# Layer-norm roots of a feed-forward on GpSimd: two instructions in place of four, epsilon and the sign of the mean on VectorE

## The diff under test

GpSimd keeps the power and one multiplication.

Before, GpSimd ran an addition of epsilon, a subtraction for the minus sign of the mean, the power to -0.5, and the multiplication for the bias, with semaphores between them. After, VectorE, once it has mean and variance, adds epsilon to the variances and turns the sign of the means in place; GpSimd runs the power and the multiplication. The tiles `zero` and `eps` and two semaphores go away, and with them two memsets; the counts of `made` move by one. The plan of the feed-forward takes 0.9 in place of 1.5 for a root, lets its norm be placed 0.3 in place of 0.7 after it, and takes 0.45 in place of 0.3 for the last part of a `stat`. Nothing changes in the attention.

```diff
-    COST = {"stat": (0.4, 0.45, 0.3), "choose": (0.4, 0.55), "table": (0.05,), "shift": (0.3,),
+    COST = {"stat": (0.4, 0.45, 0.45), "choose": (0.4, 0.55), "table": (0.05,), "shift": (0.3,),
...
                 pool.append(("root", *job[1:]))
-                pool_t += 1.5
-                norms.append((pool_t + 0.7, ("norm", *job[1:])))
+                pool_t += 0.9
+                norms.append((pool_t + 0.3, ("norm", *job[1:])))
...
-        zero = sb("f_zero", [P, B])
-        eps = sb("f_eps", [P, B])
...
             def root(which, q):
                 k = ROOT[which, q]
                 pool.wait_ge(s["stat"], k + 1)
-                r, minus = rstd[:, k % 4], bias[:, k % 4]
-                pool.tensor_tensor(r, mv[:, k % 4, :, 1], eps[:], ALU.add).then_inc(s["eps"], 1)
-                pool.tensor_tensor(minus, zero[:], mv[:, k % 4, :, 0], ALU.subtract).then_inc(s["minus"], 1)
-                pool.wait_ge(s["eps"], 2 * k + 1)
-                pool.tensor_tensor(r, r, neg_half[:], ALU.pow).then_inc(s["eps"], 1)
-                pool.wait_ge(s["eps"], 2 * k + 2)
-                pool.wait_ge(s["minus"], k + 1)
-                pool.tensor_tensor(minus, minus, r, ALU.mult).then_inc(s["root"], 1)
+                r = rstd[:, k % 4]
+                pool.tensor_tensor(r, mv[:, k % 4, :, 1], neg_half[:], ALU.pow).then_inc(s["pow"], 1)
+                pool.wait_ge(s["pow"], k + 1)
+                pool.tensor_tensor(bias[:, k % 4], mv[:, k % 4, :, 0], r, ALU.mult).then_inc(s["root"], 1)
...
                     for b in range(B):
                         last = dve.bn_aggr(mv[:, k % 4, b], stats[:, k % 4, b])
-                    last.then_inc(s["stat"], 1)
+                    link(last)
+                    dve.tensor_scalar(mv[:, k % 4, :, 1], mv[:, k % 4, :, 1], EPS, None, ALU.add)
+                    dve.tensor_scalar(mv[:, k % 4, :, 0], mv[:, k % 4, :, 0], -1.0, None, ALU.mult).then_inc(s["stat"], 1)
```

More of the change, by code:

```diff
@@ L1118, in feed_forward @@
         EXPERT = psum[0:1, 3, 2 * E - P:2 * E]
-        names = """const made wh wl taps_in taps_a taps_v taps_d taps_p stat eps root xn lgc sm ex mask rank idx tb tab
-                   turned t x xd g sg m twice a ah al d y link sum1 lags conv silu sum3 more zero minus norm""".split()
+        names = """const made wh wl taps_in taps_a taps_v taps_d taps_p stat pow root xn lgc sm ex mask rank idx tb tab
+                   turned t x xd g sg m twice a ah al d y link sum1 lags conv silu sum3 more norm""".split()
         s = {n: sem("f_" + n) for n in names}
@@ L1264, in _ @@
                 gate_up_rows(i)
-            sp.wait_ge(s["made"], 7)
+            sp.wait_ge(s["made"], 6)
             load_rows(1)
@@ L1301, in _ @@
         def _(pool):
-            pool.memset(eps[:], EPS).then_inc(s["made"], 1)
             pool.memset(neg_half[:], -0.5).then_inc(s["made"], 1)
@@ L1306, in _ @@
             for i, lo in enumerate((0, 64)):
-                pool.wait_ge(s["made"], 4 + i)
+                pool.wait_ge(s["made"], 3 + i)
                 pool.memset(ysh[lo:lo + 16].rearrange("p a b e -> p (a b e)"), 0.0).then_inc(s["made"], 1)
-            pool.wait_ge(s["made"], 6)
+            pool.wait_ge(s["made"], 5)
             pool.memset(warm[:], 0.0).then_inc(s["made"], 1)
@@ L1313, in _ @@
             pool.memset(tri, 1.0).then_inc(s["made"], 1)
-            pool.wait_ge(s["made"], 10)
+            pool.wait_ge(s["made"], 9)
             pool.affine_select(out=tri, in_=tri, compare_op=ALU.is_gt, fill=0.0, base=0, pattern=[[1, P]],
                                channel_multiplier=-1).then_inc(s["made"], 1)
-            pool.memset(zero[:], 0.0).then_inc(s["zero"], 1)
-            pool.wait_ge(s["zero"], 1)
-            pool.wait_ge(s["const"], 16)
             def root(which, q):
@@ L1456, in _ @@
             act.activation(tw[:, 0:2], tw[:, 0:2], ACT.Sigmoid).then_inc(s["taps_a"], 1)
-            act.wait_ge(s["made"], 11)
+            act.wait_ge(s["made"], 10)
             act.activation(before[:], tri, ACT.Copy).then_inc(s["taps_a"], 1)
```

## The program it belongs to

```python
x = x + attention(layernorm(x))
x = x + ffn(layernorm(x))          # 16 experts, top 6, and a shared expert
x = x + conv(layernorm(x))         # a long convolution along the first axis, then silu
x = x + ffn(layernorm(x))          # the same weights

def layernorm(x, eps=1e-05):
    m = mean(x, axis=-1); v = var(x, axis=-1)
    return (x - m) / sqrt(v + eps)
```

## The kernel as it stood

| what | value |
|---|---|
| time, median of 3 (lowest to highest) | 2105.03 us (2101.87 to 2110.35) |
| the profiled execution's own time | 2105.06 us |
| span of its trace | 2103.2 us |
| TensorE busy (matmuls) | 1874.7 us, 89% of the span |
| VectorE busy | 1453.5 us, 69% |
| ScalarE busy | 1180.9 us, 56% |
| GpSimd busy | 1117.4 us, 53% |
| scatters on GpSimd (L1350) | 384 issues, 378.9 us |
| gathers on GpSimd (L1365) | 384 issues, 379.0 us |

### Its profile

The page is one execution under the profiler, slowest core; times in us unless marked ns, Lnnn a source line. Parts: engine busy times, 40 slices in busy tenths (PEclk is TensorE's granted clock), DMA queues, the critical chain, the costliest instruction groups (busy, mean ns, idle before and its releaser), DMA issues. The chain is left out here.

```text
span 2103.2 us, 41493 instructions
## 1 busy us (share of the span) xinstructions
PE 1874.7 (89%) x10922; PEld 1308.2 (62%) x10922; DVE 1453.5 (69%) x3682; ACT 1180.9 (56%) x3164; POOL 1117.4 (53%) x1284
## 2 busy tenths in 40 slices
PE   5887999899975899999999999996999199999996
PEld 4434444444523677777777777775777177777775
DVE  4767788688784676555687687764877077868766
ACT  3565676576673665555566556553555055555553
POOL 1434455355593377666620463577636655656645
PEclk9797999899887799999999999998999599999998
DMA  3296796666433766777865786545867278788843
GB/s 112 39 220 143 211 224 127 212 138 111 91 50 94 232 193 191 238 227 220 217 163 143 205 220 190 165 157 166 215 173 227 108 188 232 223 226 243 218 122 106
DMA packets 458006, 367.08 MB, mean 175 GB/s; under 512 B 302144, under 2 KB 422528, under 8 KB 457088
## 3 DMA queue, kind: packets, MB, share of 16 engines
q1 hardware_dynamic: 420160, 262.15, 47.4%
q0 software_dynamic: 36864, 100.71, 15.3%
q10 hardware_dynamic: 768, 1.57, 0.5%
HBM read 215.11 MB, written 185.99 MB: 191 GB/s over the span
## 5 line engine op out<-in xcount | busy, mean ns | idle before, releaser
L1804 PE MATMUL ffn_psum<-w,xt 128*128 (+1 forms) x2152 | 737.8, 466 | 33.4 <-DVE xt L1572 19.8
L1833 PE MATMUL ffn_psum<-wd,ah 128*128 (+1 forms) x1806 | 524.0, 359 | 11.4 <-DVE al L1577 10.8
L1365 POOL DMA_INDIRECT rows<-ys,idx x384 | 379.0, 987 | 281.4 <-DMA rows<-ys,idx 100.7
L1804 PEld LDWEIGHTS ffn_psum<-w,xt 128*128 128x128 f32 x2152 | 369.5, 192 | 163.2 <-issue 48.5
L1833 PEld LDWEIGHTS ffn_psum<-wd,ah 128*128 128x128 f32 x1806 | 335.5, 191 | 124.7 <-issue 14.7
L471 DVE TENSOR_TENSOR a<-a 128x1024 f32<-128x1024 f32 (+2 forms) x304 | 328.5, 1106 | 95.4 <-ACT a L367 95.2
L1390 ACT ACTIVATE sg<-ffn_psum 128x176 f32<-128x176 f32 x602 | 189.9, 315 | 341.6 <-PE ffn_psum L1804 340.8
L1562 DVE TENSOR_TENSOR ac<-sg,ffn_psum 128x176 f32<-128x176 f32 x602 | 202.0, 336 | 258.5 <-ACT sg L1390 183.8
L1350 POOL DMA_INDIRECT xs<-xn,idx x288 | 286.8, 996 | 175.7 <-issue 75.2
L367 ACT ACTIVATE a<-attn_psum 128x1024 f32<-128x1024 f32 (+1 forms) x320 | 290.4, 942 | 132.2 <-PE attn_psum L691 131.8
L1833 PE MATMUL ffn_psum<-wd,al 128*128 (+1 forms) x1204 | 313.2, 282 | 0.0
(11 more groups left out here) (191 smaller groups left out, 2136.0 us busy)
## 6 DMA issues: line engine op xcount, KB each, us to landing
ys<-yo SPq DMA_DIRECT2D x474, 128.0 KB
xin<-xs SPq DMA_DIRECT2D x936, 64.0 KB
acc<-x SPq DMA_DIRECT2D x24, 512.0 KB, 4.8
qt<-by_head SPq DMA_DIRECT2D x42, 256.0 KB, 8.3
kt<-by_head SPq DMA_DIRECT2D x42, 256.0 KB, 8.7
xs<-x SPq DMA_DIRECT2D x3, 2944.0 KB, 20.7
by_head<-sq SPq DMA_DIRECT2D x14, 512.0 KB, 6.6
by_head<-cs SPq DMA_DIRECT2D x14, 512.0 KB, 7.8
```

The costliest lines, as they stand in the source:

```text
L1365: pool.indirect_dma_start(rowset(q, b)[:, k, :], None, ys[g % 3][0:NBK[g] * P, :], bass.IndirectOffsetOnAxis(at, 0)).then_inc(s_rows[j % 4 ...
L1804: last = pe.matmul(GU(n)[:, 0:wide], x[:, k * P:(k + 1) * P], of(k), start=k == 0, stop=k == KE - 1)
L1833: last = pe.matmul(Y(m), a[:, part * P:part * P + P], of(i), start=opens and j == 0, stop=closes(n) and j == len(terms) - 1, skip_group_ch ...
```

## Forecast, written ahead of the run

TensorE was taken to bound most of the time, except a 1640 to 1680 us stall behind GpSimd's scatters and their indices. Instructions 1 us plus plan 6 us made 7 us, so 2098 us, range 2074 to 2120 us.

## Measured

The kernel now needs 1.2% less time.

The new kernel takes 2076.78 us (median of 4, 2075.94 to 2085.18) against 2103.68 us (median of 4): a ratio of 0.988, 95% interval 0.9859 to 0.9902, or 26.9 us less. The profiled executions have spans of 2074.1 and 2103.2 us.

The account below looks back on a forecast made before the run.

Parts of the forecast that it names:

- Where the end is set: Near 1640 to 1680 us, delays in the chain to a group's indices or GpSimd's list ahead of scatters move the end.
- What the instructions save: Root chain from statistics to bias: latency falls 0.1 us at most, GpSimd relieved 0.4 us a root; about 1 us.
- The plan as the larger term: Second feed-forward: norms placed about one item (near 2 us) earlier, stalled group's indices 4 to 8 us sooner; 6 us taken.
- the long stall at 1640 us: SyncE's queue waits 51.1 us for a group's last scatter; the stall shrinks by as much as indices come sooner.
- The way to the other side: ScalarE's norm or block placed too early, or a longer 51.1 us stall: 15 to 20 us more; slower, chance 0.24.

## Review

### Why the prediction was right in direction and too small in size

The prediction took the change to save 1 us by its instructions and 6 us by the plan, 2098 us in all. The kernel took 2076.78 us where it had taken 2103.68 us, 26.9 us less. That is inside its range of 2074 to 2120 us, but only 2.8 us from the edge, and the gain is about four times the 7 us of the sum. The chances put no more on a gain of over 0.5% than on none (0.38 each); the gain was 1.2%.

**Where the end is set: held.** The prediction said that GpSimd's scatters and the chain that leads to a group's indices set the end in a stall of the second feed-forward, and that all else hides behind the matmuls. The fifth group's first block ran 115.4 us after that group's first scatter before the change and 114.9 us after it. Holding up the fourth group's first scatter by 18.4 us in the new kernel made the fifth group's first scatter 16.4 us late, its first block 15.2 us late, and the time 0.3 to 0.4% longer; with the fourth group's scatter 4.8 us late the time did not grow.

**What the instructions save: small, as said, and not even that is seen.** The prediction gave them 1 us. VectorE's two new instructions take 0.171 + 0.163 us where 0.3 us were estimated, the shortest way from statistics to bias went from 1.66 to 1.64 us, and with the new instructions and the old plan the kernel took 2106.58 us, ratio 1.0011 (0.9987 to 1.0036) to before.

**The plan as the larger term: right, and sized at 6 us where it was about 26 us.** This is the step that failed. With the old instructions and the new plan the kernel took 2079.26 us, ratio 0.9899 (0.9839 to 0.9959), the gain of the whole change (0.988, 0.9859 to 0.9902) within the intervals. The estimate took each root's norm to come up to one item (one step of TensorE's list, 2 us) sooner and added up two or three of them; that makes 4 to 6 us, and the 4 to 8 us that it wrote have no source for their upper end. In fact the norm ahead of the convolution for the fourth group's last tile stands just one item sooner, 266 in place of 267. The indices of that group came 17.7 us sooner, at 1309.0 in place of 1326.7 us, as the order of VectorE's list changed: the plan hands VectorE the next ready job and doesn't interrupt it. Before, a sum of gathered rows in four parts was taken up between the end of the convolution's sum and its addition to x, and this step took 9.56 us from start to start in place of 2.57 us; other such jobs came between the statistics and the choosing of experts. It was not the place of that norm that did this: with only the slack between root and norm put back, the norm stands at 267 again, and the convolution is added at item 274 all the same, where it had been 280.

**One stall was overlooked.** The prediction looked at the long stall at 1640 us alone. There was a first one near 1426 us, where SyncE, which issues the loads of the blocks, waited 23.6 us for the fourth group's scatter and TensorE 15.2 us for its blocks. The change removed it (0.2 us). SyncE's second wait, in the long stall, went from 51.1 to 43.2 us and TensorE's from 46.2 to 39.6 us; 15.2 + 6.6 = 21.8 us of the 29.1 us by which the profiled spans differ. That the long stall shrank by 6.6 us, close to the 6 us of the prediction, is luck: the prediction took it to shrink by as much as the indices come sooner. They came 20.8 us sooner, and TensorE, without the first stall, reached the long one sooner too.

**Where the rest lies.** The lead over the kernel before is 12.2 us at the fourth group's first block, 21.3 us at the fifth group's first and 26.0 us at its fifth, and 26.9 us at TensorE's last item. The step from 21.3 to 26.0 us is that of four items that compute gate logits: before, they stood between these blocks, where they took 4.7 us; after, they run ahead of the first one, where TensorE stands still anyway. With them put back between the blocks the distance from the first to the fifth block grew from 7.7 to 12.4 us again, and the kernel took 2083.39 us, ratio 0.9901 (0.987 to 0.9932), which is not clear of the new kernel. How the gain divides between the start of the fourth group's scatter and the rest of the new order is open: with that scatter started as late as before (1327.9 us, before 1327.2 us), the kernel took 2085.91 us, ratio 0.9913 (0.9885 to 0.9942), so about two thirds of the gain stayed.

**The way to the other side did not come.** Feared was that a norm placed too early stops ScalarE, or that the long stall grows, with about 2122 us, a time outside the range that the prediction gave. The new kernel has one wait of ScalarE for a bias, of 1.9 us, and the stall shrank. The danger is real, though: where the fourth group's first scatter was held up by 18.4 us, ScalarE stood 7.4 us before a norm, its root being behind the scatters in GpSimd's list, and TensorE stood 5.9 us. The Trainium skill, "PSUM — Partial Sum Buffer", section "Engine vs sequencer instructions", states that the queues of ScalarE, VectorE and GpSimd are strictly first in, first out; the 7.4 us agree with it.

**The main cause, in a sentence.** The kernel is faster because the plan's new numbers let VectorE reach the indices of the fourth and fifth group 17.7 and 20.8 us sooner, so that the scatters, behind which TensorE had waited 15.2 and 46.2 us, start and end sooner; the fifth group's first block ran 21.3 us sooner, and the shorter root has no measurable part in it. The gain hangs on the whole set of numbers: with only the slack between root and norm put back from 0.3 to 0.7, a sum of rows stood ahead of the fifth group's choosing again, SyncE's second wait became 56.5 us, and the time was 2094.86 us, ratio 0.9971 (0.9951 to 0.9991).

### What to carry to other kernels

Where a plan with assumed costs fixes the order of an in-order engine's list, a change of a cost is a change of the program: measure the numbers and the code apart, in both combinations, before crediting either. Look for the long jobs that stand between the links of the chain that feeds a stall; a small change of an assumed cost can let in or keep out a job of several items. Before predicting, list every long wait of the queue that feeds the blocks, not only the longest.

### What the runs showed of the hardware that was not expected

The power on a tile of 128x4 takes GpSimd about 1.05 us in the roots, five times the multiplication's 0.20 us, and 16 of them in a row on independent outputs take 15.68 to 17.43 us, 0.98 to 1.09 us each: issued back to back, they show next to no overlap. So the two instructions that the change took from GpSimd were the cheap ones, 0.20 and 0.22 us.
